# A composite convolution on even and odd columns of two samples, in five steps of 256 columns, with its kernels placed by DMA

### What is the reference?

```
for i, typ in enumerate(('same', 'upsample', 'same', 'downsample')):
    s = style @ mod_w[i].T + mod_b[i]                        # one style for each sample
    weight = SCALE * weights[i] * s[:, None, :, None]
    weight = weight * rsqrt(sum(weight**2, (2, 3)) + EPS)[:, :, None, None]
    same:       out = conv(x, weight, 3 taps, pad 1) + b
    upsample:   out = blur(conv_transpose(x, weight, stride 2) + b)
    downsample: out = conv(blur(x), weight, stride 2) + b
# layer 0: 512 columns of a row are a token's features
g, u = silu(x @ Wg[e].T), x @ Wu[e].T
out  = sum over the 4 chosen experts of cw[e] * ((g * u) @ Wd[e].T) + the shared expert
# layer 1
out  = x @ W_base.T + b_base + sum over the 2 chosen of w[e] * (x @ A[e].T) @ B[e].T
```

### What was edited?

`apply` no longer takes 4 samples on 128 rows at once. It takes two pairs of samples, one after the other. The rows of xin are now 2 samples x 32 channels x 2 phases: rows 0 to 63 hold the even columns and rows 64 to 127 the odd ones, 256 of each, and the result has the same two phases in its 128 rows. A pair needs five steps of 256 columns, so a group has 2 x 5 x 3 = 30 matmuls of 256 columns in place of 27 of 512. The high and low parts of a weight lie side by side, so the weights are read with a stride of two elements. The composites of both stages are first made in a compact form (one operation on each of ScalarE and VectorE for a group), and SyncE then places each into the matrices with 8 DMAs of 32 rows x 5 steps x 128 elements (runs of 512 bytes; 1280 runs for a group). x is loaded twice, once for each phase. The result's rows are written by 4 pieces of 32 rows x 253 columns on ScalarE and 4 on VectorE, with a stride of two, where ScalarE had written 128 x 506 at once. The order of the first stage's loop is changed too, and GpSimd no longer splits the first three weight packages into high and low parts ahead of the loop but in 12 pieces within it, one after each x_low of a group, with its scatters two pairs later than before. A package is split in two large pieces later, where it was eight.

```diff
-REACH = 4
-XW = L + 2 * REACH
+REACH, PH = 2, L // 2
+XW = PH + 2 * REACH
+STEPS5 = 5
+INNER = PH - 3
+PART2 = 2 * C
+TAPROW = (K0 + 2) * PART2
...
-        xin, xin_at = at("xin", [P, 2, 2, XW], R)
+        xin, xin_at = at("xin", [P, 2, 2, 2, XW], R)
...
-        kernel0, kernel0_at = at("composite", [P, 2, 2, K0, P], R)
+        kernel0, kernel0_at = at("composite", [P, 2, 2, STEPS5, 2, 2 * PART2], R)
...
+        def place_kernel(eng, c, g):
+
+            u = g % 2
+            if g > 1:
+                eng.wait_ge(s_conv[c], g - 1)
+            else:
+                eng.wait_ge(s_blank, 1 + c)
+            hold(eng, s_a0, NG * c + g + 1)
+            for pair in range(2):
+                for b in range(2):
+                    src = compact(c, g)[(2 * pair + b) * C:(2 * pair + b + 1) * C, :]
+                    for q in range(2):
+                        first = (1 - q) * PART2
+                        eng.dma_start(kernel0[64 * q + C * b:64 * q + C * b + C, u, pair, :, b, :].bitcast(F),
+                                      src[:, first:first + STEPS5 * 2 * PART2]
+                                      .rearrange("p (d n) -> p d n", d=STEPS5).bitcast(F))\
+                           .then_inc(s_placed[c][u], 16)
...
+            def both_phases(dst, rows, loaded):
+
+                for q in range(2):
+                    sp.dma_start(dst[64 * q:64 * q + 64, :, 0:L - q], rows.rearrange("(a p) l -> p a l", a=2)[:, :, q:L])\
+                      .then_inc(loaded, 16)
...
             for i in range(NB):
                 for u in range(2):
+                    if 2 * i + 3 + u < NG:
+                        load_x(2 * i + 3 + u)
                     keep_crow(2 * i + u)
-                    if 2 * i + 4 + u < NG:
-                        load_x(2 * i + 4 + u)
+                    if i + 1 < NB:
+                        place_kernel(sp, 0, 2 * i + 2 + u)
...
-        def a0_high0(act, g):
-
-            u = g % 2
-            act.wait_ge(s_p0, g + 1)
-            act.wait_ge(s_conv[0], g - 1) if g > 1 else act.wait_ge(s_blank, 1)
-            for b, rows in enumerate(blocks(0, g)):
-                ins = act.activation(kernel0[rows, u, 0, :, rows],
-                                     bank[4 + u][rows, 0:K0 * C].rearrange("p (n m) -> p n m", m=C), ACT.Copy,
-                                     scale=mod_s[rows, 0, 0, g:g + 1])
-            ins.then_inc(s_a0h, 1)
...
+        def a0_high(act, c, g):
+
+            act.wait_ge(s_p0, c * NG + g + 1)
+            if c == 0 and g > 1:
+                act.wait_ge(s_placed[0][g % 2], 128 * (g // 2))
+            act.activation(taps_of(c, g, 0), bank[4 + g % 2][:, 0:K0 * C], ACT.Copy,
+                           scale=mod_s[:, c, 0, g:g + 1]).then_inc(s_a0h, 1)
...
+        def conv_pieces(c, g, b, move):
+
+            u = g % 2
+            for pair in range(2):
+                rows = slice((2 * pair + b) * C, (2 * pair + b + 1) * C)
+                for p in range(2):
+                    ins = move(crow[rows, u, 4 - p:4 - p + 2 * INNER - 1:2],
+                               bank[u][(2 * b + p) * C:(2 * b + p + 1) * C, pair * PH + 2 - p:pair * PH + 2 - p + INNER],
+                               scl[rows, c, 3, g:g + 1], beta[rows, c, g:g + 1])
+            return ins
...
         def apply(pe, c, g):
             u = g % 2
-            pe.wait_ge(s_a0, g + 1) if c == 0 else pe.wait_ge(s_placed, g + 1)
+            pe.wait_ge(s_placed[c][u], 128 * (g // 2 + 1))
             pe.wait_ge(s_xl[c], g + 1)
             if g > 1:
                 pe.wait_ge(s_crow[c], g - 1)
-            products(pe, bank[u][:, :],
-                     [(lambda p, n=n: kernel0[:, u, p, n, :], lambda q, n=n: xin[:, u, q, 2 * REACH - n:2 * REACH - n + L])
-                      for n in range(K0)]).then_inc(s_conv[c], 1)
+                pe.wait_ge(s_crowv[c], g - 1)
+            for pair in range(2):
+                mm = products(pe, bank[u][:, pair * PH:(pair + 1) * PH],
+                              [(lambda p, d=d: kernel0[:, u, pair, d, :, :].rearrange("k b n -> k (b n)")[:, p::2],
+                                lambda q, d=d: xin[:, u, q, pair, 2 * REACH - d:2 * REACH - d + PH])
+                               for d in range(STEPS5)])
+            mm.then_inc(s_conv[c], 1)
...
@@ the loop of the first stage, TensorE
+                if i > 1:
+                    ranks(i - 2, 3, (224, 480))
                 apply(pe, 0, 2 * i)
...
-                if i > 1:
-                    ranks(i - 2, 3, (224, 480))
+                if n < NB:
+                    if i > 1:
+                        pe.wait_ge(s_ranked, i - 1)
+                    back1(pe, n)
                 if i > 0:
                     for u in range(2):
                         turn_rows(pe, 0, 2 * i - 2 + u)
                 if n < NB:
-                    if i > 1:
-                        pe.wait_ge(s_ranked, i - 1)
-                    back1(pe, n)
+                    back0(pe, 2 * n)
                 apply(pe, 0, 2 * i + 1)
                 if i > 0:
                     gate(i - 1)
                 if n < NB:
-                    for u in range(2):
-                        back0(pe, 2 * n + u)
+                    back0(pe, 2 * n + 1)
...
@@ GpSimd
             load_pack(0)
             load_pack(1)
             pool.wait_ge(s_edges, 1)
-            split_pack(0)
-            load_pack(2)
             pool.wait_ge(s_bias_step, 8)
-            split_pack(1)
-            load_pack(5)
...
-            split_pack(2)
-            load_pack(3)
...
             for i in range(NB - 1):
+                for u in range(2):
+                    if 2 * i + u < EARLY_PACKS * PIECES:
+                        pool.wait_ge(s_xl[0], 2 * i + 3 + u)
+                        early_piece(2 * i + u)
+                if i > 1:
+                    scatters(i - 2)
+            for i in (NB - 3, NB - 2):
                 scatters(i)
```

More of the change, by code:

```diff
@@ L270, in build @@
         s_p0, s_a0h, s_a0 = sem("a0_sums"), sem("a0_high"), sem("a0_ready")
-        s_placed = sem("kernel_placed")
+        s_placed = [[sem(f"kernel_placed{c}{u}") for u in range(2)] for c in range(2)]
         s_xends = sem("x_ends_ready")
@@ L277, in build @@
         s_ranked = sem("ranks_read")
-        s_x = [[sem(f"x_loaded{c}{u}") for u in range(2)] for c in range(2)]
+        s_x0 = sem("x_loaded")
+        s_x1 = [sem(f"x1_loaded{u}") for u in range(2)]
         s_xh = [sem(f"x_high{c}") for c in range(2)]
@@ L283, in build @@
         s_crow = [sem(f"crow_ready{c}") for c in range(2)]
+        s_crowv = [sem(f"crow_second_half_ready{c}") for c in range(2)]
         s_xt = [sem(f"xt_bank{c}") for c in range(2)]
@@ L369, in _ @@
             sp.dma_start(con[:, :], a["consts"]).then_inc(s_const, 16)
[L370 to L371 removed]
+            def both_phases(dst, rows, loaded):
+                for q in range(2):
+                    sp.dma_start(dst[64 * q:64 * q + 64, :, 0:L - q], rows.rearrange("(a p) l -> p a l", a=2)[:, :, q:L])\
+                      .then_inc(loaded, 16)
+            both_phases(xrow, a["x"][0], s_x0)
             by_row = a["x"].rearrange("g p l -> p g l")
@@ L601, in a1_low, with a0_low @@
             for w in range(2):
[L602 to L618, removed]
+                lower(dve, A1[:, 1, w, :], bank[3][:, w * 256:w * 256 + K1 * C],
+                      scale_of(c, 0, 2 * (n % NB) + w), A1[:, 0, w, :]).then_inc(s_a1, 1)
+        def a0_low(dve, c, g):
+            dve.wait_ge(s_a0h, c * NG + g + 1)
+            lower(dve, taps_of(c, g, 1), bank[4 + g % 2][:, 0:K0 * C], mod_s[:, c, 0, g:g + 1],
+                  taps_of(c, g, 0)).then_inc(s_a0, 1)
         def x_low(dve, c, g):
@@ L622, in x_low, with conv_rows_v @@
             dve.wait_ge(s_xh[c], g + 1)
-            part = lambda p: xin[:, u, p, REACH:REACH + L]
-            dve.tensor_tensor(part(1), xrow[:, u, :], part(0).bitcast(F), SUB).then_inc(s_xl[c], 1)
+            part = lambda p: xin[:, u, p, :, REACH:REACH + PH]
+            dve.tensor_tensor(part(1), x_rows(c, g)[:, :, 0:L:2], part(0).bitcast(F), SUB).then_inc(s_xl[c], 1)
+        def conv_rows_v(dve, c, g):
+            u = g % 2
+            dve.wait_ge(s_conv[c], g + 1)
+            if c == 0 and g > 1:
+                dve.wait_ge(s_saved[u], 16 * (g // 2))
+                dve.wait_ge(s_xt[0], g - 1)
+            conv_pieces(c, g, 1, lambda out_, in_, scale, bias: dve.tensor_scalar(out_, in_, scale, bias, MUL, ADD))\
+                .then_inc(s_crowv[c], 1)
         def xt_low_of(dve, c, g):
@@ L1321, in _, with around @@
             clear_pads()
+            def around(taps):
+                for n in (0, (K0 + 1) * PART2):
+                    dve.memset(taps[:, :, n:n + PART2].bitcast(F), 0.0)
             def square_sums(c):
@@ L1473, in _ @@
                     routing[i - 2][2](3, (224, 480))
-                if i > 0:
-                    for u in range(2):
-                        xt_low_of(dve, 0, 2 * i - 2 + u)
```

(15 more changed lines are left out.)

155 lines of the change are left out of this document (91 added, 64 removed).

### Where does the old version spend its time?

How to read it: one execution, slowest core, us unless ns; L and a number is a source line. 1 busy time by engine, 2 the same in 40 slices (tenths; PEclk the granted TensorE clock), 3 DMA queues, 4 the chain that set the end, 5 groups by cost and what they waited for, 6 DMA issues and landing times.

```text
span 1094.8 us, 17072 instructions
## 1 busy us (share of the span) xinstructions
PE 980.0 (90%) x4926; PEld 813.3 (74%) x4927; DVE 488.8 (45%) x1305; ACT 387.0 (35%) x831; POOL 438.2 (40%) x544
## 2 busy tenths in 40 slices
PE   6797899988898999999799999999588887889998
PEld 6686788877776777777577777777588676668886
DVE  6745555544463342332222323222278645454455
ACT  3332443422332334333333333433245323324331
POOL 4384333335480440367798900000337624400011
PEclk9988999996998999999999999999698888889999
DMA  6424334437673444546456333333447635521121
GB/s 156 177 90 172 135 135 145 144 129 261 212 245 126 152 116 150 170 143 237 159 193 214 113 98 113 100 111 125 137 139 230 228 134 173 192 78 58 59 77 57
DMA packets 67181, 160.98 MB, mean 147 GB/s; under 512 B 12736, under 2 KB 12736, under 8 KB 64448
## 3 DMA queue, kind: packets, MB, share of 16 engines
q1 hardware_dynamic: 37920, 64.69, 20.4%
q0 software_dynamic: 15392, 70.56, 18.8%
q10 hardware_dynamic: 13824, 25.17, 6.0%
HBM read 100.55 MB, written 59.83 MB: 147 GB/s over the span
## 4 chain that ended last, share of the span: by engine, by line
PE 70%; DVE 14%; DMA 6%; POOL 3%; ACT 2%; issue 2%; SPq 2%; ACTq 0%; POOLq 0%; DVEq 0%
PE bank L639 54%; PE bank L649 4%; PE bank L1096 4%; DVE csum L1642 4%; DMA x_rows<-csum 3%; DVE composite L580 2%; PE bank L1114 2%; POOL pack L1800 1%; PE bank L752 1%; DMA xrow<-x_rows 1%; PE bank L657 1%; DVE xin L624 1%; DVE A L580 1%; PE bank L703 1%; ACT composite L533 1%
## 5 line engine op out<-in xcount | busy, mean ns | idle before, releaser
L639 PE MATMUL bank<-pack,xT 128*128 (+1 forms) x1344 | 368.0, 415 | 18.1 <-POOL pack L1800 9.5
L639 PEld LDWEIGHTS bank<-pack,xT 128*128 128x128 f32 x1344 | 245.1, 194 | 65.4 <-issue 12.3
L639 PE MATMUL bank<-xin,composite 128*128 128x512 f32 x864 | 216.6, 408 | 13.2 <-DVE composite L580 13.2
L639 PEld LDWEIGHTS bank<-xin,composite 128*128 128x128 f32 x864 | 167.2, 196 | 53.4 <-DVE composite L580 15.2
L639 PE MATMUL bank<-pack,zT 128*128 (+1 forms) x576 | 153.6, 403 | 11.6 <-DVE zT L1587 11.5
L1582 DVE TENSOR_TENSOR xT<-bank,xT 128x512 fp32r<-128x512 f32 x96 | 66.3, 692 | 193.0 <-ACT xT L877 192.9
L649 PE MATMUL bank<-A,back_taps 128*128 128x224 f32 (+2 forms) x720 | 112.8, 319 | 30.3 <-DVE A L580 23.6
L639 PEld LDWEIGHTS bank<-pack,zT 128*128 128x128 f32 x576 | 106.7, 190 | 42.5 <-DVE zT L1587 11.7
L649 PEld LDWEIGHTS bank<-A,back_taps 128*128 128x128 f32 x720 | 106.3, 212 | 33.4 <-DVE A L580 22.3
L1834 POOL DMA_INDIRECT sorted_x<-prow,slot x64 | 62.5, 976 | 110.5 <-DVE slot L1427 93.2
L567 ACT ACTIVATE crow<-bank,beta,scl 128x506 f32<-128x506 f32 x32 | 24.8, 776 | 219.6 <-PE bank L639 157.7
(11 more groups left out here) (286 smaller groups left out, 1144.0 us busy)
## 6 DMA issues: line engine op xcount, KB each, us to landing
tin<-sorted_x SPq DMA_DIRECT2D x80, 256.0 KB, 3.1
tile_y<-ty ACTq DMA_DIRECT2D x80, 256.0 KB, 3.5
rawp<-in_packs POOLq DMA_DIRECT2D x13, 1552.0 KB, 7.8
raw<-in_packs POOLq DMA_DIRECT2D x5, 1552.0 KB, 7.9
xrow<-in_x SPq DMA_DIRECT2D x16, 256.0 KB, 2.9
token_x<-crow SPq DMA_DIRECT2D x16, 256.0 KB, 2.1
prow<-token_x POOLq DMA_DIRECT2D x16, 256.0 KB, 3.2
tin<-token_x SPq DMA_DIRECT2D x16, 256.0 KB, 3.2
```

Source lines behind the costliest of these rows:

```text
L639: mm = pe.matmul(dst, lhs(p), rhs(q), start=start and k == 0, stop=stop and k == n - 1)
```

### What were the times without the change?

| what | value |
|---|---|
| median of 3 runs | 1094.38 us (1088.59 to 1095.1) |
| the profiled execution, its own time | 1096.61 us |
| its span in the profile | 1094.8 us |
| PE busy | 980.0 us (90%) |
| PEld / DVE / ACT / POOL busy | 813.3 / 488.8 / 387.0 / 438.2 us |
| PE on the composite's 864 matmuls of 512 columns (L639, both stages) | 216.6 us |
| chain that ended last | PE 70%, DVE 14%, DMA 6%, POOL 3% |
| DMA queue q1 | 37920 packets, 64.69 MB, 20.4% of 16 engines' span |
| token_x<-crow on the SyncE queue, from issue to landing | 2.1 us |

### What happened to the run time?

The kernel now needs 2.5% more time.

The changed kernel takes 1119.88 us (median of 4 runs, 1117.12 to 1127.56) beside 1094.74 us for the kernel before on the same chip: ratio 1.025, 95% interval 1.0217 to 1.0283. It is 2.5% slower; 1032 us was forecast. The profiled execution took 1118.44 us, its span is 1116.6 us.

A forecast was written before the change was run, and what follows sets the result against it. TensorE was taken to set the pace in both convolution stages. Savings of 34 + 8 + 8 + 17 + 8 less 13 us gave 62 us, so 1032 us from 1094.74, range 1002 to 1074 us.

The forecast's parts named there:

- Less work for TensorE: Both convolution stages: a group's composite matmuls fall from 6.6 to 4.5 us, saving 34 us over 16 groups of a stage.
- The first stage should get nearly all of that: First convolution stage: shorter matmuls on TensorE, busy 28.34 of 30 us, shorten the stage by nearly all of 34 us.
- 8 us for the lost wait: First stage: composites built one apply earlier end TensorE's wait for them, 11.5 us in the stretch shown; worth 8 us.
- takes perhaps 5 us and has about 10: First stage: placing a group's composite takes perhaps 5 us and has about 10 us available.
- The splits of weight packages moved out of VectorE's way, 8 us: Ahead of the first loop: moving GpSimd's splits frees an x_low of 11.04 us on the chain; 8 us counted.
- The early half of the second stage, 8 us gain: Second stage, early half: TensorE already idles and waits for sums and DMAs, so 8 of 17 us are gained.
- The late half (groups 8 to 15), 17 us gain: Second stage, late half: TensorE, busy 39.40 of 40 us, sets the pace, so the full 17 us are gained.
- 13 us back: Cost of 8 result pieces a group on ScalarE and VectorE and 16 more SyncE issues a pair: 13 us lost.
- The rival, transfers at 94 ns a packet, about 1110 us: Placing transfers: 512-byte packets at 94 ns grow the first stage's pass to 27 us; slower by over 1%: chance 0.08.

### Why was the prediction wrong?

**Main cause.** The change took 71 us of work from TensorE and gave both convolution stages loops that do not pass through that work: VectorE's queue, SyncE's queue and the loads beside it. The largest loss is in the early half of the second stage, the four passes of groups 0 to 7: 158.3 us where they took 122.6. On the chain of waits of these passes the issue of the DMAs that place the composites takes 17.2 us, the rest of SyncE's queue 6.5 us more, the loads of the second layer's input, which are twice the bytes, 26.2 us where they took 14.9, and the pieces that write the result on VectorE 7.3 us. Each added part but the larger loads was also taken out or moved: with all result pieces on ScalarE, off VectorE's queue, the four passes took 142.6 us (15.7 less); with no placement after the first two groups 145.1 us (13.2 less); with the input's loads issued ahead of a placement 151.2 us. The pieces' place in VectorE's queue and placing are so the two large parts, and the 2.5 us between them are hardly more than the 1.9 us by which two executions of one and the same stage differed. Pieces on ScalarE and loads ahead together gave 137.9 us. No run reached 122.6. What is left is in good part the loads, 33.1 us of the chain in that last run; they grew when nothing held them back any more, as they then ran beside GpSimd's gathers. Whether single loads of the old size would bring the rest back was not run.

**Less work for TensorE: right in total, in part by luck.** A matmul of 256 columns with its weights was put at 150 ns, and 960 of them kept it busy for 145.4 us, 151 ns each. But this is a mean of two speeds. At the full clock 30 matmuls took 3.63 us, 121 ns each, also with weights read at a stride of two elements; in the applies behind a wait they took 5.2 to 6.3 us at a lower clock. Busy time fell from 216.6 to 145.4 us, 71 us where 68 were forecast.

**"The first stage should get nearly all of that", 34 us, and 8 us for the lost wait: wrong, and this step failed first.** The step was that TensorE sets the pace, so that shorter applies shorten the pass. TensorE was busy 28.34 of 30 us there, but in the changed kernel the way through x_low (the input's low part), the result's pieces, the gate's sums, its choice and the ranks on VectorE takes up the pass. Five passes took 24.7 us each, 24.0 before. TensorE waited 29.8 us in seven passes for the choice. With the ranks' sums put back behind the first apply of a pass, where they stood before, a pass took 24.4 us and the wait, 29.2 us, was for the placed composite. With all pieces on ScalarE a pass took 27.3 us, as ScalarE then made its part of the composites later. No run took both waits away, so that these two ways alone bound the pass is argued. A high busy share of one engine says what shortening it may give at most; what it gives is set by the next loop, and I had not timed that one.

**Placing "takes perhaps 5 us and has about 10": mis-sized.** The 8 issues of a group alone held SyncE's queue for 5.1 to 6.2 us, 0.6 to 0.8 us each, where a transfer of 128 rows took 0.33 us to issue; landing comes on top. With the ranks out of the way TensorE waited for it in every pass, 29.2 us in seven.

**The splits of weight packages moved out of VectorE's way, 8 us: right.** x_low, the input's low part, took 0.69 us where it had stood for 11.04 us beside GpSimd's splits, and from the first matmul of group 2 to that of group 3, where it stood, the changed kernel takes 8.5 us in place of 18.1, 9.6 less. It was not run alone. SBUF — State Buffer of the Trainium skill, section SBUF: two separate sides, says that VectorE, in an operation with two SBUF inputs, and GpSimd, in one that reads SBUF, share a port pair that one holds for a whole instruction while the other stops. The trace of before agrees and shows more: x_low began at 82.28 us and ended at 93.32, and GpSimd's row of 16 splitting operations, one behind the other, ended at 92.76, so the wait was for the row and not for one instruction.

**The early half of the second stage, 8 us gain: wrong by 44 us, the largest miss.** I had seen that it waits for sums and DMAs and took that to mean that a shorter apply gives less there. It means that what is added to that loop costs in full. In one pass the chain had 5.4 us of placement issues, 2.8 us more for the loads of the layer's input and 2.3 us of pieces on VectorE, and the pass took 42.6 us where it took 32.4.

**The late half (groups 8 to 15), 17 us gain: wrong by 24 us.** It took 123.1 us where it took 116.1. With the result's pieces cut to 2 columns, which takes away under half of their time, it took 114.6 us, so the pieces cover the loss; even then only 1.5 us of the 17 appeared. ScalarE's and VectorE's pieces stand one after the other on the way to the last layer's products, through x_high and x_low, and TensorE's clock fell while it waited (0.86 of full from 993.5 us on, 0.97 before).

**"13 us back" for pieces and issues: far too small.** It was one sum for both stages, taken as extra work. They are places in queues, and the loops go through them in every pass: in the early half alone the two have 24.5 us of the chain.

**The rival, transfers at 94 ns a packet, about 1110 us: near the time, by another mechanism.** A 512-byte packet cost 32 ns. With a fifth of the runs in the second stage one run took 1110.31 us, 10 us less than 1119.88, of which 3.8 us lie in that stage; transfers are a part and not the main one.

### What carries over to other kernels?

When one engine is busy nine tenths of a loop, time the second-longest loop before counting on the first one's saving: follow one pass through every queue in program order, and ask what a new instruction stands ahead of. Where a stage already waits for something, price what is added to that path in full, each pass. An edit that trades a few large operations for many small ones (8 pieces of 0.55 us for one of 0.78, 8 DMAs for 4 copies) moves the cost to queue slots and issue time, and taking away one of the new waits tends to show the next. A transfer that no longer waits starts at another time: look at what moves then. Here the loads freed from the queue met GpSimd's gathers and took up to 10.9 us.

### What was not expected of the hardware?

- What a load met counted more than where it stood in a queue. By the packet records the loads of the second layer's input took 5.9 to 10.9 us beside 129 to 256 packets of GpSimd's gathers, 4096 bytes each, with at most 35 of the placements' packets; they took 3.9 to 4.6 us beside under 50 of the gathers' and under 90 of the placements' packets. The kernel before had it too: 7.31 us beside 243 gather packets, 3.44 us beside 23.
- The issue of a DMA did not go with its runs: 32 or 160 runs of 512 bytes over 32 rows took a median of 0.59 and 0.60 us of SyncE's queue, 0.63 us of ScalarE's. One of 128 rows in whole rows took 0.33 us, and one of 64 rows x 2 about 0.6.
- By the packet records of the changed kernel a 512-byte packet took 32 ns of a DMA engine in the mean and one of 2048 bytes on the same queue 117 ns (median 84). A row of 2044 bytes, x from its second element on, took 133 ns (median 135), more than the longer row.
- A result piece of 32 rows x 253 columns took 568 ns on ScalarE; 128 rows x 506 columns had taken 776 ns. A quarter of the rows and half of the columns cost 73%. With 2 columns a piece still took 344 ns there, and 283 ns on VectorE (546 ns with 253 columns).
- The clock gave part of the gain back. Between 123 and 222 us the granted clock was 0.83 where it was 1.00; the apply that followed TensorE's wait of about 4 to 6 us took 5.2 to 6.3 us, the other one of the pass, with no wait ahead, 3.63 us, the same 30 matmuls. The two levels are 1.2 and 2.4 GHz.
